# A two-layer decoder on one core: the second and third part of the split queries move from GpSimd to VectorE, with new written orders

## The chip, the core and the metric

The kernel runs on one core of a Trainium2 chip. Five instruction queues work side by side: TensorE (PE in the rows; its weight loads are PEld), VectorE (DVE), ScalarE (ACT), GpSimd (POOL) and SyncE (SP), which here only starts transfers. Each queue runs its instructions strictly in the order in which they were written, and they meet at semaphores: an instruction that waits holds up everything written behind it on its own queue. The metric is the device time of one execution in microseconds, the median of the runs.

## The reference

Eight sequences of 256 rows of width 128 pass through two decoder layers, with a normalised residual step each time:

```
x = x + ssm(layernorm(x))                     # state-space mixer, its own layernorm inside
x = x + cross_attention(layernorm(x), ctx)    # "x0": 16 heads of 8, 64 context rows
x = x + mla_and_moe(layernorm(x))             # "s0": 16 heads of 4 over 256 rows, then 8 experts, top 2
x = x + attention(layernorm(x))               # "s1": 16 query heads of 8, 4 key heads
x = x + cross_attention(layernorm(x), ctx)    # "x1": rotary, 4 key heads
x = x + mlp(layernorm(x))                     # "f": 128 -> 512 -> 128, gelu
```

Scores are softmaxed over the keys, with the row maximum taken off. All of it is float32.

## The kernel before

One program does all eight sequences ("batches" 0 to 7). Each batch is a list of small steps, made by `stream(b)`; batches 0 to 3 run first, interleaved, and batches 4 to 7 take over their buffers (`SLOTS = 4`). A step has a kind, a layer, a batch and a number, and has instructions on one to four engines. `ORDER` gives, for each engine, one character a step: a digit is the next step of that batch that this engine takes part in, a letter a to h the next step of a side list of the batch (scores, values, experts), w to z a step on the context of a pair of batches, and a `+` ahead of a PE step is one matmul of the bf16 identity, 128x512, into a bank that the next step will use. Nothing reads its result. So the order of every queue is written down; no scheduler runs on the chip.

The kinds of step that matter here:

- T1 to T6 ("m"): the state-space mixer. T1 takes moments on VectorE, the inverse deviation on GpSimd (lines 782 to 791) and transposes. T6 ends it: GpSimd forms the residual base (lines 847, 850, 852: two scalings, two additions) and VectorE adds it to TensorE's result (line 1173). Z blanks tiles for the later batches on GpSimd (lines 832 to 841).
- C: the context of a pair. Its keys are split into bf16 parts on GpSimd (lines 753 to 758), transposed by TensorE (line 1573), and copied out by VectorE (line 1220).
- P1, P2, P3: norm, query and key projection, and the split. A float32 query is written as a sum of three bf16 parts, so that the scores can run as bf16 matmuls. P2 ends on VectorE with the bias (line 1235). Part one of P3 is a cast on ScalarE (line 986). Parts two and three, the split proper, stand on GpSimd where `far_split` is true (lines 826, 827, 829) and on VectorE where it is false (the same three operations, lines 1281 to 1284).
- Q: TensorE transposes the split queries (line 1627) in two halves; VectorE or ScalarE copies them to QT (lines 1298, 999).
- A: scores for the maximum (lines 1643, 1648), VectorE reduces them (lines 1307, 1310). M turns the maxima round. S: the scores again, with the maximum folded in, and the exponential on ScalarE (line 1005). V: values (lines 1685, 1694). F1 to F3: division, output projection, residual.
- G and H: the two halves of an expert or of the last MLP (lines 1747, 1760). H ends on VectorE (lines 1387, 1395).

All eight T6 must stand ahead of the first S on TensorE, since both use the same banks: the first S waits until VectorE has emptied them.

Of the kernel before, what the change touches and what calls it, by code (L numbers as in the profile page):

```python
# [81 lines left out]

def far_split(s):

    return s.L in ('x0', 's0', 's1', 'x1')


def is_cross(s):
# [76 lines left out]

ORDER = {
    "PE": (
        "02101324032541654763756w70+06+7402++312+++5ww670+++051x40++0+00a0++30+1aaaa++++1a+++aa101+++1010+0b0bab110+0b0"
        "20+b0000+200000a0w0b0b00aa0xaa2baaa1222aa++212c1aa1c++1cacaaa+1aa1+11aac11ab11a11101bcc0110bb10bbc011bb0b13ab0"
        "b103bb200aa2a202023003b33baad2b2baad3db2b2bc2b0b32dbd01++22d1d212200cd0013cc+00cc31c00cc310002cc21232121b11221"  # L170
        "231ccbbaab1003ccbbccbaabaa300cc00aa3c3a0c0cda33ac33aa23331aa3d2a1a32daa3a3d3d1d31aad11a11dd02dd020d112b3220112"
        "3022cccdb2212ccddccd1d0b11bddd11bb11ddbbbd0b0b013bbca32bb3b2b00ca3abbabb223a223x2b232322b32d1331cd1a2xadda1330"
        "d10302dccdccd2cc02c32120032dcc11122cc033cc3c3cb33c33c+c3c33c1d13bbc3ddbbdd332ddd33d2d3b3bdbd221d2d1dd1ddddd21d"
        "21312323c223+3cc1ccy3cc33c32+++d2++2d33ddd++++222d+y+++++dyd3++3+4342553433443e5455e544e+fee55ffzeeeff4++4f4f+"
        "4f4++55e54++++++4++4444+445444+++e544e4ee4e454ee4e54eef55ee5555ee5e5e+5fee5e5ee55ffe5f5f45f4ff54f7f44ff6ye6fff"
        "74fzfff47ff67447fh66744776hhe5eee4465hhg4eeeh54hge4h5576++5g445475447gg445454457fegfgffee7ee4gf57457f577h67e77"
        "ee67767+7fh4646ee4++4g4h4h4hh7f7ee6677hhh77h5e6e6e6e65h66ee6e66e7e7ghhe55gh+55h4h5hf5g5ghg55h4g5hg466ggf6h64g5"
        "h664ffhff667ggf7ff57g55g4g5g75ffgggfgg4447755ge5777f77hh7fh6eh4e6fhffh774feefhhf67fe67ehfef7+57667756756775647"
        "56476674g7hggg657g464574g55hghgh7hf675hhh776h7gh47fhh5f66ff66h+h6h66h6ff666fhgh6h5hh65g6g5hgg67ggg665gg76657gg"
        "75z7gg5gggggzgg7g77676h76+++667h+hh+h+++6+hh6+6hg76+gg7667gg++++++g+++g7g76++66776666"  # L180
    ),
    "DVE": (
        "23021560514473062741536707w06024123ww50657x40000a11003a11011100b0231100000000b200000000wx0202221c1112211111111"
        "c11011110011110a32aaa2223333aad2aa32222032d01222200001300100300222122b32232bbb00b4b3bb001300330033332331333333"
        "1111110220113021130ccccccc11111151000013ca22003322a2222222x312dd11dxd0d1200dd0d222321321122103333b33333311333b"
        "3233332212111223223c32231cy373332d22332dyy363343524443e545554f4ez55f444455544444444445444444554455555555555555"
        "45544y67z47e677h66777eee56e6hgeee445576444544444g744f7fff7f477f77767777676f446444447f7567767766665666677555555"
        "54555466664664667555475574445557ehhh6h4hh4ehh7676757777655774577744gggg47g557g55gg775f6776774566f6666666665665"
        "56576666777zz577767h66767h666g76667g77666676"
    ),  # L190
    "ACT": (
        "0210132435465767000aa11aa0000abb0202abbaaaa1aaa1aa1cca1aaa1aaaab01bc0c0bbbb00b0bb32b0b0032200002bbbb2ddbbbb0c1"
        "01dd120c3cccc113cc10cc111313c1aa11ccccaaaa3cacaccaad2a31ada2aa2d1aaddd1aa0dddd0222b20222d2b0122ddddbbddbbddbb3"
        "bbb32bb3bb2aacb3bb233b313313caa2103303cccc1c0c300ccd3c3ccccccc3dcbb2ddddddddbb2d12dd1dd2dddd131313cc3cc22dd222"
        "dd334453335eeffee44ff4545e454e5eeee5eeeeefeeeef5eeeeff4ff4ff4ff744f6ff6ff74ffff44445hh4544h54hge754554g755575e"
# [53 lines left out]
def marks(engine, s):  # L249
# [1591 lines left out]
```

## Time and profile before

| | |
|---|---|
| runs | 713.21 us median of 3 (711.94 to 716.18) |
| profiled execution | 713.38 us, span of the core 711.6 us |
| TensorE matmuls busy | 606.1 us, 85% |
| VectorE busy | 480.0 us, 67% |
| ScalarE busy | 440.5 us, 62% |
| GpSimd busy | 253.5 us, 36% |
| granted TensorE clock, mean | 0.969 |

The profiled execution lasts 1.8 us more than the span of its instructions. A busy TensorE is not one at its peak, and a busy share is a mean over stages that have different limits.

### The profile page before, as it was taken

Reading aid. Unit: us, or ns where it says so; the run is one execution under the profiler, and the core shown is the slowest. Engines: PE = TensorE matmul, PEld = TensorE weight load, DVE = VectorE, ACT = ScalarE, POOL = GpSimd, SP = SyncE. Lnnn points to the kernel's source line nnn. Section 1 sums busy time; section 2 is a strip of 40 time slices with the busy share of each in tenths; the row PEclk is TensorE's granted clock in tenths of the full one; section 3 lists DMA queues with packets and bytes.
Section 4 is the critical chain, followed back from the end, with each engine's and each line's share of the span. In section 5 each row is a group of like instructions: output and inputs, shape, how many; then the busy total and the mean of one; then the engine's idle time right before and its main releaser. Section 6 shows DMA issues by size and latency. Waiting matters only on the chain.

```text
span 711.6 us, 13368 instructions
## 1 busy us (share of the span) xinstructions
PE 606.1 (85%) x5031; PEld 415.5 (58%) x5076; DVE 480.0 (67%) x1364; ACT 440.5 (62%) x876; POOL 253.5 (36%) x455
## 2 busy tenths in 40 slices
PE   4775778999999998989877778898999998999776
PEld 1554434586675765865545533586765576865544
DVE  6364586857877767777755567666698866877552
ACT  4610245877887678776634437767778878567433
POOL 5896954243132213250443253303332403321331
PEclk9897999999999999999999999999999999999999
DMA  6700000000000000000000000000000000000000
GB/s 209 271 0 8 1 1 2 1 2 2 1 2 2 1 2 1 9 2 3 9 8 9 17 1 2 2 1 1 2 1 3 2 1 1 2 11 1 9 2 15
DMA packets 11528, 11.05 MB, mean 16 GB/s; under 512 B 4008, under 2 KB 10568, under 8 KB 11208
## 3 DMA queue, kind: packets, MB, share of 16 engines
q1 hardware_dynamic: 11464, 10.20, 4.5%
q8 instruction: 40, 0.66, 0.4%
q14 instruction: 24, 0.20, 0.1%
HBM read 8.86 MB, written 1.07 MB: 14 GB/s over the span
## 4 chain that ended last, share of the span: by engine, by line
PE 53%; DVE 20%; POOL 15%; ACT 7%; issue 3%; DMA 1%; another core or an unknown queue 0%; ACTq 0%; DVEq 0%; POOLq 0%
PE psB L1747 9%; PE psA L1760 8%; PE psO L1694 6%; DVE negmax L1310 5%; PE psB L1668 5%; PE psA L1648 5%; PE psM L1627 3%; POOL qs L827 3%; ACT P L1005 2%; DVE negmax L1307 2%; POOL qs L829 2%; POOL spare L826 2%; DVE QT L1298 2%; POOL rstd L791 1%; PE psM L1720 1%
## 5 line engine op out<-in xcount | busy, mean ns | idle before, releaser
L1005 ACT ACTIVATE P<-psB 128x512 f32<-128x512 f32 x320 | 178.1, 598 | 70.9 <-PE psB L1662 34.6
L1310 DVE TENSOR_REDUCE negmax<-psA 128x2 bf16<-128x512 f32 x256 | 166.0, 689 | 37.1 <-PE psA L1648 22.7
L1668 PE MATMUL psB<-QT,kz_s 128*128 128x256 bf16 x512 | 90.9, 275 | 6.9 <-ACT P L1005 3.1
L1012 ACT ACTIVATE P<-psB,W 128x256 f32<-128x256 f32 x160 | 66.1, 471 | 32.1 <-PE psB L1747 28.6
L1648 PE MATMUL psA<-kz_s,QT 128*128 128x512 bf16 x211 | 75.7, 386 | 10.0 <-DVE negmax L1310 4.9
L1694 PE MATMUL psO<-P,vp 128*32 128x256 f32 x1024 | 69.0, 389 | 1.7 <-ACT P L1005 1.6
L1747 PE MATMUL psB<-xnT,w 128*128 128x256 f32 x256 | 66.1, 390 | 0.1
L1760 PE MATMUL psA<-w,P 128*128 128x128 f32 x512 | 65.8, 277 | 0.2
L1668 PEld LDWEIGHTS psB<-QT,kz_s 128*128 128x128 bf16 x512 | 40.8, 98 | 42.7 <-ACT P L1005 16.9
L784 POOL TENSOR_SCALAR veps<-mv 128x2 f32<-128x2 f32 x40 | 9.0, 226 | 155.0 <-DVE mv L1117 154.4
L1387 DVE SCALAR_TENSOR_TENSOR x<-psA,qf,x 128x128 f32<-128x128 f32 x128 | 38.8, 345 | 37.1 <-PE psA L1760 36.6
L1760 PEld LDWEIGHTS psA<-w,P 128*128 128x128 f32 x512 | 61.7, 192 | 2.1 <-issue 0.6
L1627 PE MATMUL psM<-identb,qs 128*128 128x128 bf16 x448 | 36.2, 222 | 20.9 <-POOL qs L829 20.7
L1307 DVE TENSOR_REDUCE negmax<-psA 128x8 bf16<-128x512 f32 x64 | 41.8, 682 | 15.3 <-PE psA L1643 15.1
L1747 PEld LDWEIGHTS psB<-xnT,w 128*128 128x128 f32 x256 | 46.5, 194 | 6.7 <-ACT P L1005 0.9
L1648 PEld LDWEIGHTS psA<-kz_s,QT 128*128 128x128 bf16 x256 | 24.4, 99 | 37.8 <-DVE negmax L1310 18.5
L946 ACT COPY xnT<-psM 128x256 f32<-128x256 f32 x40 | 14.9, 373 | 50.8 <-PE psM L1495 50.4
L1627 PEld LDWEIGHTS psM<-identb,qs 128*128 128x128 bf16 x448 | 28.5, 99 | 30.2 <-POOL qs L829 26.4
L1298 DVE COPY QT<-psM 128x1024 bf16<-128x1024 bf16 (+1 forms) x48 | 30.7, 641 | 21.7 <-PE psM L1627 21.6
L1694 PEld LDWEIGHTS psO<-P,vp 128*32 128x32 f32 x1024 | 27.4, 110 | 26.9 <-issue 10.2
L782 POOL TENSOR_SCALAR veps<-mv 128x2 f32<-128x2 f32 x16 | 3.1, 191 | 98.4 <-DVE mv L1117 97.8
L826 POOL TENSOR_TENSOR spare<-qf,qs 128x256 f32<-128x256 f32 (+1 forms) x32 | 19.8, 620 | 50.0 <-ACT qs L986 49.8
(252 smaller groups left out, 1205.4 us busy)
## 6 DMA issues: line engine op xcount, KB each, us to landing
P<-decay_rows SPq DMA_DIRECT2D x4, 512.0 KB, 5.9
w<-expert_w SPq DMA_DIRECT2D x2, 1024.0 KB, 10.0
x<-x SPq DMA_DIRECT2D x8, 128.0 KB, 5.4
QT<-spare SPq DMA_DIRECT2D x64, 4.0 KB
y<-base SPq DMA_DIRECT2D x8, 128.0 KB, 1.8
W<-weights SPq DMA_DIRECT2D x1, 940.0 KB, 6.5
rows<-bias_rows SPq DMA_DIRECT2D x1, 680.0 KB, 7.1
wc<-state_out SPq DMA_DIRECT2D x1, 512.0 KB, 9.0
```

What stands on the lines that cost most here:

```text
L1005: act.activation(P[:, p, :, :].rearrange("p a s -> p (a s)"), psB[:, s.u % B_BANKS, :], ACT.Exp, scale=LAYERS[s.L]["scale"]).then_inc(b_dr ...
L1012: ins = act.activation(P[:, p, f, :], psB[:, s.u % B_BANKS, f * S:f * S + S], ACT.Gelu, bias=bias[:, n:n + 1])
L1298: dve.tensor_copy(dst, src).then_inc(misc_drained[m], 1)
L1307: dve.tensor_reduce(maxima(s), ps.rearrange("p (m a c) -> p a m c", a=2, c=C), AX.X, ALU.max, negate=True).then_inc(a_drained[s.a % A_BANK ...
L1310: dve.tensor_reduce(maxima(s), ps.rearrange("p (h c) -> p h c", h=2), AX.X, ALU.max, negate=True).then_inc(a_drained[s.a % A_BANKS], 1)
L1387: ins = dve.scalar_tensor_tensor(x[s.b][:, t, :], ps[:, t * D:t * D + D], gate[j][:, t, s.q:s.q + 1], x[s.b][:, t, :], ALU.mult, ALU.add)
L1627: ins = pe.transpose(bf(m)[:, i * S + t * 128:i * S + t * 128 + 128], qs[L["W"]][previous(s, "P3", s.L).qset][:, h:h + HB, :], identb[:, :])
L1648: ins = pe.matmul(ps, QT[j][:, h // L["HB"], t * 128:t * 128 + 128], keys_of(s)[:, kv:kv + 2, :].rearrange("p h s -> p (h s)"), start=True ...
L1668: ins = pe.matmul(ps[:, i * S:i * S + S], keys_of(s)[:, kv + i, kc * 128:kc * 128 + 128], QT[j][:, h // L["HB"], :], start=True, stop=True)
L1694: ins = pe.matmul(psO[32 * c:32 * c + 32, s.o, u, :], vp[j][:, lo:lo + 32], P[:, sources[2 * kc + c // 2].p, c % 2, :], start=(half == 0 a ...
L1747: ins = pe.matmul(psB[:, s.u % B_BANKS, f * S:f * S + S], w[:, n * 128:n * 128 + 128], src[:, :], start=True, stop=True)
L1760: ins = pe.matmul(psA[:, s.a % A_BANKS, t * D:t * D + D], P[:, g.p, n % 2, t * 128:t * 128 + 128], w[:, k * D:k * D + D], start=(n == 0), ...
```

## The change

`far_split` becomes false in all layers. With it, P3 of each of 32 batch-layers has its second and third part on VectorE and none on GpSimd, and TensorE's Q waits for VectorE's mark in place of GpSimd's. ScalarE's cast stays. All five strings of `ORDER` are written anew: VectorE's has 736 steps for 704, GpSimd's 124 for 140 (in s0 and s1 GpSimd keeps P3 for the keys), and the identity matmuls are 113 for 108 and stand in other places.

```diff
 def far_split(s):
 
-    return s.L in ('x0', 's0', 's1', 'x1')
+    return s.L in ('none',)
...
 ORDER = {
     "PE": (
-        "02101324032541654763756w70+06+7402++312+++5ww670+++051x40++0+00a0++30+1aaaa++++1a+++aa101+++1010+0b0bab110+0b0"
+        "03120124301457645637562w700++26042ww1++34+++007+++5603x17000a500aa1aa1+++aaa10110100b+10bb1+a00+++++00b000b002"
...
     "POOL": (
-        "20153446775302610ww0641711050002x2211133220033331102002201x10140332211221333322y5334y55744644555z6747477666554"
+        "204315762164w0500w374172560001x332111224003313210022x111000332252117633322yy543344554z454777666556447775554446"
```

The two halves that P3 chooses between are these, on GpSimd and on VectorE:

```python
mark(pool.tensor_tensor(rest, q, p1[:, :, 0, :], ALU.subtract))
mark(pool.tensor_tensor(p2, q.unsqueeze(2).broadcast_to([128, T * H, 2, d]), p1[:, :, 0:2, :], ALU.subtract))
pool.tensor_tensor(p3[:, :, 0, :], rest, p2[:, :, 0, :], ALU.subtract).then_inc(far_split_done, 1)
...
mark(dve.tensor_tensor(p2, q.unsqueeze(2).broadcast_to([128, T * H, 2, d]), p1[:, :, 0:2, :], ALU.subtract))
mark(dve.tensor_tensor(rest, q, p1[:, :, 0, :], ALU.subtract))
dve.tensor_tensor(p3[:, :, 0, :], rest, p2[:, :, 0, :], ALU.subtract).then_inc(near_split, 1)
```

On GpSimd, near the start of the program, the bases of the mixer are followed by the split of the first pair's context keys (the kw rows). Before, these rows follow one another (x6 and x1 are batches 6 and 1; kz_s02 and base1 hold their bases; veps0 and rstd0 are P1 of batch 0):

```order
L847 TENSOR_SCALAR kz_s02<-x6,mv6,rstd6 128x128 x2
L850 TENSOR_TENSOR kz_s02<-x6,kz_s02 128x256
L852 TENSOR_TENSOR kz_s02<-kz_s02,rows 128x256
L847 TENSOR_SCALAR base1<-x1,mv1,rstd1 128x128 x2
L850 TENSOR_TENSOR base1<-x1,base1 128x256
L852 TENSOR_TENSOR base1<-base1,rows 128x256
L784 TENSOR_SCALAR veps0<-mv0 128x2
L791 TENSOR_TENSOR rstd0<-veps0,minus_half 128x2
L753 TENSOR_TENSOR kw<-ckf,zero 128x16x24
L755 TENSOR_TENSOR kres<-ckf,kw 128x128
L756 TENSOR_TENSOR kw<-ckf,kw 128x16x2x8
L758 TENSOR_TENSOR kw<-kres,kw 128x16x8
```

In the change, the same place on GpSimd reads:

```order
L847 TENSOR_SCALAR kz_s00<-x4,mv4,rstd4 128x128 x2
L850 TENSOR_TENSOR kz_s00<-x4,kz_s00 128x256
L852 TENSOR_TENSOR kz_s00<-kz_s00,rows 128x256
L753 TENSOR_TENSOR kw<-ckf,zero 128x16x24
L755 TENSOR_TENSOR kres<-ckf,kw 128x128
L756 TENSOR_TENSOR kw<-ckf,kw 128x16x2x8
L758 TENSOR_TENSOR kw<-kres,kw 128x16x8
L847 TENSOR_SCALAR base0<-x0,mv0,rstd0 128x128 x2
L850 TENSOR_TENSOR base0<-x0,base0 128x256
L852 TENSOR_TENSOR base0<-base0,rows 128x256
L847 TENSOR_SCALAR kz_s01<-x5,mv5,rstd5 128x128 x2
```

Before, the context split stands behind all eight bases; in the change it stands behind four (batches 2, 1, 6, 4), ahead of those of 0 and 5. The last two bases, of batches 3 and 7, come later still: behind P1 and the residual base of batch 0 and the second context split, and ahead of the first blanking step Z. Also, the eight T1 now follow one another on GpSimd; before, the base of batch 4 stood ahead of the last two.

On VectorE, near the end of the program, batch 6 is in its last attention (x1). Before, the rotary steps end in qf2, one reduction of batch 7 (negmax3) and the copy of its turned maxima (spare3) follow, and then the copy of the turned queries of batch 6 (QT2), which needs TensorE's transposes and so GpSimd's split:

```order
L1250 TENSOR_TENSOR qf2<-qf2,spare2 128x256
L1307 TENSOR_REDUCE negmax3<-psA 128x2x4
L1301 COPY spare3<-psM 16x128
L1298 COPY QT2<-psM 128x1024
L1307 TENSOR_REDUCE negmax2<-psA 128x2x4 x2
```

In the change:

```order
L1250 TENSOR_TENSOR qf2<-qf2,spare2 128x256
L1301 COPY spare3<-psM 16x128
L1281 TENSOR_TENSOR qs1<-qf2,qs1 128x32x2x8
L1282 TENSOR_TENSOR spare2<-qf2,qs1 128x256
L1284 TENSOR_TENSOR qs1<-spare2,qs1 128x32x8
L1298 COPY QT2<-psM 128x1024
L1307 TENSOR_REDUCE negmax2<-psA 128x2x4 x2
```

The three operations of the split have come in, and the reduction of batch 7 has moved ahead of the projection. The same three rows come in at 32 places of VectorE's queue, between P2 and Q, with 0 to 10 other steps between P2 and them.

## Rows read from the trace of the kernel before

**Rows 1.** The page: busy time, share of the span and instructions of each engine.

```profile
PE 606.1 (85%) x5031; PEld 415.5 (58%) x5076; DVE 480.0 (67%) x1364; ACT 440.5 (62%) x876; POOL 253.5 (36%) x455
```

**Rows 2.** Busy time in a stretch: PE, PEld, DVE, ACT, POOL, granted clock, DMA.

```profile
180.00:240.00 60.00, 56.93 (x480) 38.39 (x485) 47.22 (x132) 46.82 (x98) 16.02 (x28) 1.00 0.01 2
```

**Rows 3.** Waits of PE: what waited, for whom; total us, times, longest.

```profile
PE psM L1627 <- POOL qs L829: 20.7, 17, 2.1
PE psM L1573 <- POOL kw L758: 8.2, 2, 7.7
...
PE psA L1648 <- DVE negmax L1310: 4.9, 17, 0.6
```

**Rows 4.** Timeline of POOL at the start: start, length, instruction.

```profile
24.87 1.65 POOL L847 TENSOR_SCALAR kz_s<-x,mv,rstd 128x128 f32<-128x128 f32 x2
...
32.41 1.65 POOL L847 TENSOR_SCALAR kz_s<-x,mv,rstd 128x128 f32<-128x128 f32 x2
...
55.98 0.72 POOL L852 TENSOR_TENSOR base<-base,rows 128x256 f32<-128x256 f32 x1
...
57.67 0.83 POOL L753 TENSOR_TENSOR kw<-ckf,zero 128x384 bf16<-128x384 f32 x1
...
59.70 0.43 POOL L758 TENSOR_TENSOR kw<-kres,kw 128x128 bf16<-128x128 f32 x1
```

**Rows 5.** Timeline of the other engines, 60 to 77 us; idle before in brackets.

```profile
60.18 1.03 PE L1573 MATMUL psM<-identb,kw 128*128 128x128 bf16 x8 [7.72 <-POOL kw L758]
...
61.25 1.78 DVE L1220 COPY kblk<-psM 64x512 bf16<-64x512 bf16 x4 [7.60 <-PE psM L1573]
...
64.85 0.42 DVE L1162 SCALAR_TENSOR_TENSOR kz_s<-kz_s 128x256 f32<-128x256 f32 x1
...
65.69 0.42 DVE L1167 SCALAR_TENSOR_TENSOR kz_s<-kz_s 128x256 f32<-128x256 f32 x1
...
66.91 0.61 DVE L1235 SCALAR_TENSOR_TENSOR qf<-psM,rstd,rows 128x128 f32<-128x128 f32 x2 [0.79 <-PE psM L1583]
...
71.04 0.62 PE L1627 MATMUL psM<-identb,qs 128*128 128x128 bf16 x8 [1.87 <-POOL qs L829]
...
76.61 0.61 PE L1662 MATMUL psB<-QT,kblk 128*128 128x256 bf16 x4
```

**Rows 6.** POOL's split by line: count, busy us, mean ns, idle before.

```profile
L827 POOL TENSOR_TENSOR qs<-qf,qs 128x512 bf16<-128x512 f32 (+1 forms) x32 | 32.8, 1025 | 0.0
...
L829 POOL TENSOR_TENSOR qs<-spare,qs 128x256 bf16<-128x256 f32 (+1 forms) x32 | 19.8, 620 | 2.5
L826 POOL TENSOR_TENSOR spare<-qf,qs 128x256 f32<-128x256 f32 (+1 forms) x32 | 19.8, 620 | 50.0 <-ACT qs L986 49.8
```

**Rows 7.** Groups by line: VectorE's operations nearest in kind, and the identity matmuls.

```profile
L1310 DVE TENSOR_REDUCE negmax<-psA 128x2 bf16<-128x512 f32 x256 | 166.0, 689 | 37.1 <-PE psA L1648 22.7 <-remote 11.5 <-PE psA L1760 1.7
...
L1485 PE MATMUL psM<-identb 128*128 128x512 bf16 x58 | 19.7, 424 | 0.2
...
L1250 DVE TENSOR_TENSOR qf<-qf,spare 128x256 f32<-128x256 f32 x8 | 3.4, 425 | 0.3
```

**Rows 8.** Timeline of the last two splits, of batches 7 and 6.

```profile
667.61 0.63 PE L1627 MATMUL psM<-identb,qs 128*128 128x128 bf16 x8 [1.50 <-POOL qs L829]
...
679.11 0.83 ACT L986 CAST qs<-qf 128x768 bf16<-128x768 f32 x1 [0.73 <-DVE qf L1250]
...
680.02 0.67 POOL L826 TENSOR_TENSOR spare<-qf,qs 128x256 f32<-128x256 f32 x1 [2.98 <-ACT qs L986]
...
682.60 0.62 PE L1627 MATMUL psM<-identb,qs 128*128 128x128 bf16 x8 [1.89 <-POOL qs L829]
```

**Rows 9.** Timeline at 692 us: VectorE and GpSimd side by side.

```profile
692.58 0.73 POOL L873 TENSOR_TENSOR base<-x,rows 128x256 f32<-128x256 f32 x1
...
692.65 1.43 DVE L1121 TENSOR_SCALAR qf<-x,mv,rstd 128x128 f32<-128x128 f32 x2 [1.13 <-POOL rstd L791]
```

**Rows 10.** The same VectorE operation in the first stage, by line.

```profile
L1121 DVE TENSOR_SCALAR on<-x,mv,rstd 128x128 f32<-128x128 f32 x8 | 2.3, 337 | 0.0
```

More of the change, by code:

```diff
@@ L172 @@
[L172 to L180, printed above, removed]
+        "03120124301457645637562w700++26042ww1++34+++007+++5603x17000a500aa1aa1+++aaa10110100b+10bb1+a00+++++00b000b002"
@@ new lines @@
+        "00200abw0b000aaxa+00+aaa2aaba22212c21+11aa1cc++aaaa1c1aa11aca1b1a11a111c0cb10110b1b30b1b10bcbb31a0b1b00bb200aa"
+        "202023a200333bbaadb2baa2dd3bb2b2cb2b302bdd01+22d1d22120dc03+0cc103c0c001cc3c+00+1cc00122121221b2123b32cc11aabb"
+        "1003ccbbccbaaba3a00c0c0aa3c3a0c0c3daa33caa323331aa3d2a1a332daaa31d3d3d1aad11a11d2d0dd10d022b112232201130c22bdc"
+        "c22ccddccd1d0b11bddd11bb1d1dbbbd0b0b013bbca032bb32bb30acab2bbb32aab232x232322b233132da1cdxa1d2a1dd30130320cdcd"
+        "ccd2cc23c02200213cc1d1122cc033ccb3c3c33c33c+c3c3c3bd1b1c33ddbbdd323ddd332dd3b3bdbd221d21dd1dddddd21d13221323c3"
@@ new lines @@
+        "2+23+cc1ccy3cc3c33+232+d2+++3++dd++++++++2dd22y++d++dyd4+343+3+55+++23433443e54555ee4f4ee++5f+fzee5eff4+++4ff4"
+        "4f45++5+5e4+++++44++444454444++e5+44ee44ee54ee5++e44eef54ee555ee55ee555efe5e5ee55ffe5ff545f4ff547ff44ff+6ye6ff"
+        "7fzf4fff4ff7464777fh66647745eehhe4e4465hhgeeeh546h54gghe7g55+4455474g4745445454f7gef7gfefe4gee77f554f577h67e77"
+        "ee677677fh4ee6446h+h44hh44g7eef7676hh77hh57+ee656ee6h6e66ee6e66e77ghh5eg5h4h55hh5gfg55ghh455g5hg46g6gf6h64g5h6"
+        "6f4h6ff67fggf7ff57g5g54g7g55ffgggfgg444775ge5577f77hh776fhh4ee6hffhf477efefhhf67ee67ffhf7e657+5776576674567754"
@@ L181 @@
+        "6647776gggg6647g5h4574g55hhggh7hf765h7hh767hhg74f5hhf66ff66h+h66h6h6ff666fhghh5h6h65g6g5hgg667ggg56g7g6657gg75"
+        "7+++gzggggggz7gg5g776+++76+6h7+676++hhhh+++++6hh66h++g767g6g6+7gg+++++++gg+7g76+++66776666"
     ),
     "DVE": (
-        "23021560514473062741536707w06024123ww50657x40000a11003a11011100b0231100000000b200000000wx0202221c1112211111111"
-        "c11011110011110a32aaa2223333aad2aa32222032d01222200001300100300222122b32232bbb00b4b3bb001300330033332331333333"
-        "1111110220113021130ccccccc11111151000013ca22003322a2222222x312dd11dxd0d1200dd0d222321321122103333b33333311333b"
@@ L186 @@
[L186 to L189, printed above, removed]
+        "203451027361461075435627w02640ww2074013050x006a0117500a21131011100b0011003000000b0020000002wx2002221c111221111"
@@ new lines @@
+        "111c1111011110110311042aa322aa32333ada2a22a3222302d012222000301000010300222122b2322b33bb00b3bbb300001330033332"
+        "33313313331111112020112013103c0cccccc1171116115000013ca202332022a222223x2212dx1ddd1d01200dd0d23212221311221303"
+        "3b33333333113b3332333322121121232223c3223c313y3332d22332dyy3433435424453e54555f44ez55f444455444544444444544544"
+        "4554445555555555555455544y67z7467e677766h77e6e5ee6hgeee4545744456444g4744447ff7f777ff4f77767777676f4446444476f"
+        "77677675666656666775555554555554666646646674555475574445e557hh6hh4hh4ehh76767757776577457754774gg4gg57g557g55g"
@@ L190 @@
+        "g775f67776764566f666666665666556657666777z7z7577676h6776h6666g76667g77666676"
     ),
     "ACT": (
[L192 to L195, printed above, removed]
@@ L196 @@
-        "ggeeee745765h56e7he6ee6hhhhge6hhhee5eeh5ee6eegh45ghhhhgggf4hhgggfh4gh5ff7ffg47ff7ggggf7fgggg77677f777feeff6f77"
-        "ff67fe6ef7h576654566645h76664644hhhh6hhghh6fhf6hhhhff65ghhhh5gg7gggg5gg75g75gggg7gggg666hh6hh7g7ggg76767666"
+        "0123012434576567000aa11aa0000bba020abb2aaaaaaa1a11acc1aaaa1aaaab01cbc00bb3bb00bb0bb2030b0220000b2bbb2ddbbbb0c1"
+        "d10d120c3cc31cc1cc1cc111031c311aa1ccccaaaa3cacaccaad2a31adaa2a1d2aaddd1aa0ddd2d0222b02210d2b222ddddbbddbbddbb3"
+        "bbb32bb3bb2a3a2bbcb33b31333c1aa0123303cccc1c30c00ccd3c3ccccccccd3bb2ddddddddbb2d12d1ddd2dddd131313cc3cc22dd222"
@@ L198 @@
+        "dd343453335eeffee44ff4554e454e5eeee5eeeefeeeee5feeeeff4ff4ff47ff44f6ffff764ffff44544hh4544h54h5gg47e55475555e7"
+        "g7gee4ee576h556ee7h6eehhh6ghe6hhh5eeeehee56egeh54ghhhhggghf4hgggfhg4hf57fff4g7ff7ggggff7gggg7776f7777fe6efff77"
+        "ff67eeffh67756456656466576664h44hhhh6hhhh6gfhf6hhhhff65ghhhh5gg7gggg5g7g57g5gggg7gggg666hh6hh77gggg76767666"
     ),
     "POOL": (
-        "20153446775302610ww0641711050002x2211133220033331102002201x10140332211221333322y5334y55744644555z6747477666554"
@@ L201 @@
-        "447647755454566577z75766677666"
+        "204315762164w0500w374172560001x332111224003313210022x111000332252117633322yy543344554z454777666556447775554446"
+        "65775z76667766"
     ),
     "SP": (
-        "waabbacacbbddccaadbdbaacxcbdbdc0c1dd2e3yfefeeffhhggeheghfgefehfhf4gg5hhgg76"
+        "waabbacacbbddccaaddbbaaccbdbdxc0c1ddeyf2efeeff3hhggeheghfgfeehfhfgg4hhgg576"
     ),
```

3 lines of the change are left out of this document (removed).

## The prediction

> **What bounds the kernel now.** I read the page first. TensorE's matmuls are busy for 85% of the span, VectorE for 67%, GpSimd for 36% [rows 1]. The table by stretches then shows that this is not one regime. In the body, of which 180 to 240 us stands for the rest, TensorE has work for 56.9 of 60 us while VectorE is busy 47.2 and GpSimd 16.0 [rows 2]: there the program lasts as long as TensorE's list. At the start and at the end TensorE waits. So I read its waits next. The largest is on GpSimd's split of the queries, 20.7 us in 17 waits, none over 2.1; the next is 8.2 us on the split of the context keys, 7.7 of it in one wait; waits for VectorE's reductions come to only 4.9 us [rows 3]. The reader is to see two things: the split is on TensorE's path about every second time, and VectorE, although busier, hardly ever is.
>
> The one wait of 7.7 us is at the start. GpSimd's timeline there has no gap: the last seven T6 bases run from 32.41 to 56.70 us, one after the other, 3.47 us each; then P1 of batch 0, then the context split from 57.67 to 60.13 [rows 4]. TensorE takes it up at 60.18 after 7.72 us of nothing, and VectorE's copy follows after 7.60 [rows 5]. Between 53 and 60 us GpSimd alone works.
>
> **The change, part by part.**
>
> *The order at the start.* This is the largest term, and it has nothing to do with the split. In the change the context split stands behind four bases, not eight. GpSimd's eight T1 end about 3.4 us earlier than 32.4, at 29.0, since the base that stood among them (at 24.87 [rows 4]) comes after. Four bases of 3.47 end at 42.9, the context split (2.46) at 45.4, in place of 60.13. The bases of batches 0 and 5 end at 48.8 and 52.3. VectorE adds batch 0's at about 49.3, and then has the context copies and the second context, which took from 61.25 to 64.85, 3.6 us [rows 5], so it is at 52.9. One more update and the moments of batch 0 (I put them at 1.2 us together) give 54.1; GpSimd's inverse deviation, which filled the 0.97 us between 56.70 and 57.67 [rows 4], gives 55.1. P2 takes 0.61, to 55.7. VectorE then has two T5 of 1.26 us (the first and last of three rows, 64.85 to 66.11 [rows 5]), to 58.2; ScalarE's cast of 0.83 [rows 8] is hidden behind them. The split itself, 1.54 as worked out below, ends at 59.8. So the first Q comes at 59.8 in place of 71.04, 11.2 us sooner.
>
> The first S does not come sooner by as much, as the bases of batches 3 and 7 are late next: GpSimd goes from 55.1 through a residual addition (0.72), the second context split (at most 2.46) and two bases (6.94) to 65.2, and VectorE empties the last bank after that. VectorE's queue between the first Q and this update holds a T5, two copies, a context step, two reductions and three additions; that is some 6.5 us by rows of 0.4 to 0.7 each, so it arrives at about 66.5. The first S is then near 67.5, in place of 76.61 [rows 5]. **Start: -9 us.** Bounds: -5 if late bases hold VectorE up longer, -11 if the gain at Q stays whole. Everything downstream keeps its order to within a few steps, so I carry this to the end.
>
> *The split on VectorE.* GpSimd loses 96 operations, 32.8 + 19.8 + 19.8 = 72.4 us [rows 6], and 8 small fills. One split of the large kind took from 680.02 to 682.60, where TensorE took it up: 2.58 us [rows 8]. On VectorE no such split stands in the trace. The operation of 128x256 float32 with two operands takes 0.425 [rows 7], twice per split. The one of 128x512 lies between 0.425 and twice that, 0.85; I take 0.69, the reduction of 128x512, which is the row of that size [rows 7]. Sum: 0.69 + 0.425 + 0.425 = 1.54 us, with bounds 1.3 and 1.7. So one split is ready 1.0 us sooner, if VectorE is free when the cast ends. VectorE's own load grows by 24 x 1.54 for x0, s1 and x1 plus 8 of half the size for s0, at half the price: 37 + 6 = 43 us.
>
> *What it gives.* Two of TensorE's 17 waits lie in the last 45 us, 1.50 and 1.89 us [rows 8], where little else is left to run. The second one becomes 0.9. The first one was longer because GpSimd had a context split ahead, which VectorE has not; it goes. **End: -2 us**, at most -2.5, at least -0.5. One wait, 1.87 [rows 5], is the first Q, counted above. The other 14 sum to 20.7 - 3.4 - 1.9 = 15.4. With 1.0 us off each, at most 13 us of that go. But VectorE takes its queue in order: the new order has up to ten steps between P2 and the split, two to three on average, reductions of 0.69 as a rule, where GpSimd was idle and waiting. I take half, **-6 us**, with bounds 0 and -13.
>
> *What it costs.* 43 us of VectorE's time, nearly all in the body, and where the split stands straight behind P2, up to 0.83 us of waiting for the cast, with the reductions of other batches queued behind it. TensorE waits for these through two banks of scores. At VectorE's present load that passed on 4.9 us in the whole run [rows 3]; the load goes from 67% to 74%. The price is between nothing (all of it in VectorE's own idle time, 13 us of 60 [rows 2]) and 43 us (each split shifts the reductions and TensorE has nothing else). It is nearer the lower end, as the body has four batches in flight: **+6 us**, about a seventh.
>
> *The identity matmuls.* Five more at 0.424 [rows 7]: 2.1 us if they lie on the path, nothing where they fill a wait. **+1 us.**
>
> *GpSimd and VectorE side by side.* At 692.65 two scalings take 1.43 us while GpSimd adds from 692.58 on [rows 9]; in the first stage one takes 0.337 [rows 10], so two would be 0.67. Each lost 0.38. GpSimd keeps 253.5 - 72.4 = 181 us [rows 1, 6], a quarter of the time; a quarter of 96 operations at 0.38 is 9 us on VectorE. The 72.4 us that leave GpSimd no longer disturb VectorE's other work. These two I take as equal, so **0**.
>
> The Trainium skill, page "SBUF — State Buffer", section "Who interferes with whom", says that a VectorE operation with two inputs in SBUF and a GpSimd operation that reads SBUF exclude each other, the later one waiting for the whole of the earlier. By that rule the split, which has two such inputs, would be slowed on VectorE in a way that a sum of undisturbed rows does not hold; rows 9 agree that the two engines slow each other, for an operation with one tensor input.
>
> **Sum.** -9 - 2 - 6 + 6 + 1 = -10 us against the profiled execution of 713.4 us, which is 0.2 above the median of the runs: **703.5 us**.
>
> **The rivals.**
>
> *Full gain.* VectorE absorbs the 43 us in its idle time, and TensorE's Q waits shrink by the whole 1.0 us. For it: 4.9 us of waits for reductions in all. Against it: reductions stand ahead of most splits. -9 - 2 - 13 + 0 = -24, so about 690 us.
>
> *VectorE becomes the bound (slower).* In the stretches where VectorE reduces the 16 score tiles of a batch in a row, a split of 1.54 us and a wait for the cast push all of them, TensorE finds both score banks full, and ScalarE's exponentials come late in turn. To end over 0.5% above 713.4, the body must pass on 16 + 3.6 = 20 us, nearly half of the 43, to TensorE. At two thirds, 28 us, the time is 713.4 - 9 - 2 - 6 + 1 + 28, about 725. For it: VectorE is at 47.2 of 60 in the body. Against: waits of 4.9 us at that load.
>
> *The two engines exclude each other.* If all 96 operations meet GpSimd and lose 0.38 us, VectorE carries 43 + 36 = 79 us; at half of it passed on, 713.4 - 16 + 40 = 737 us. For it: rows 9. Against: GpSimd is busy a quarter of the time.
>
> *It comes to nothing.* The start gains 5, the waits for Q move to VectorE's queue (no gain there), the end gains 1, and 6 us of load pass on: 713.4 - 5 - 1 + 6 = 713. For it: the body is bound by TensorE's list, which the change does not shorten.
>
> **Chances and range.** The forecast, 697 to 709.5: 0.51. Full gain, below 697: 0.20. Nothing: 0.14. VectorE the bound: 0.12. Exclusion: 0.03. A measurement of this kernel tells 0.5%, about 3.5 us, from no change; so faster 0.71, same 0.14, slower 0.15. The range goes from 691 to 718, and leaves out the far ends of the full gain (some 0.06) and most of the slower cases (0.12); the likeliest case alone is 697 to 709.5.
>
> **What would show it.** The context transposes of TensorE (line 1573) should start near 45 us, not 60; the first Q near 60, the first S near 67 to 68. The split on VectorE (lines 1281 to 1284) should take 0.69, 0.425 and 0.425. TensorE's waits at line 1627 should fall from 20.7 to some 10 us, now on VectorE, and those for reductions rise by a few. It is wrong if the first S is not early, if the early start is lost again before 300 us, or if TensorE's share of the stretches in the body falls below 93%.

## The result, and the profile after

The change takes 682.05 us (median of 4 runs, 681.58 to 683.45), the kernel before 713.05 (median of 4, 711.94 to 716.18): a ratio of 0.956, 95% interval 0.953 to 0.960. It is 31 us faster. The direction was forecast, the size was not: 703.5 us was predicted, and the time lies 9 us below the low end of the range.

The page of the change (busy time of each engine) answers to [rows 1]:

```profile
PE 598.3 (88%) x5035; PEld 408.1 (60%) x5081; DVE 516.1 (76%) x1468; ACT 436.9 (64%) x874; POOL 187.2 (28%) x351
```

VectorE carries 36 us more, GpSimd 66 less. TensorE is busy 8 us less, though it has the same matmuls and five more: its granted clock is 0.985 on the mean, before 0.969. The rest of the 31.7 us of span is idle time of TensorE.

Its waits (what waited, for whom; total us, times, longest) answer to [rows 3]:

```profile
PE psA L1648 <- DVE negmax L1310: 5.7, 23, 0.6
...
PE psM L1606 <- POOL kn L758: 3.3, 3, 2.2
...
PE psM L1627 <- DVE qs L1284: 2.4, 3, 0.9
```

The waits for the split fell from 20.7 us in 17 to 2.4 in 3, and those for the reductions rose by 0.8. The start, as a timeline of several engines, answers to [rows 4, 5]:

```profile
41.10 1.01 POOL L753 TENSOR_TENSOR kw<-ckf,zero 128x384 bf16<-128x384 f32 x1
...
46.76 0.61 PE L1573 MATMUL psM<-identb,kw 128*128 128x128 bf16 x8
...
55.43 0.60 DVE L1235 SCALAR_TENSOR_TENSOR qf<-psM,rstd,rows 128x128 f32<-128x128 f32 x2
...
58.71 0.69 DVE L1281 TENSOR_TENSOR qs<-qf,qs 128x512 bf16<-128x512 f32 x1
...
60.25 1.03 PE L1627 MATMUL psM<-identb,qs 128*128 128x128 bf16 x8
...
67.72 0.76 PE L1662 MATMUL psB<-QT,kblk 128*128 128x256 bf16 x4 [0.46 <-DMA QT<-spare]
```

The start came as forecast: the first Q at 60.25 (forecast 59.8), the first S at 67.72 (67.5). To see where the rest comes from, set each Q of the change beside the same Q of before. The lead is 10.8 us at the first, 9.3 at the eighth (104.34 beside 113.64) and still 9.5 at 264.91. Then it grows: 16.7 at 328.74, 23.0 at 395.76, 28.4 at 480.70, where the first wave of batches runs out and the second comes in. It stays near 28 up to 614, and 31.7 stand at the end. In the two waves themselves, nothing is gained.

So the largest part of the gain, 18.8 us, falls in the change of the waves. This is that whole stretch, from the same Q to the same Q, of before and then of the change (length; busy PE, PEld, DVE, ACT, POOL; granted clock), and TensorE's waits for the split in it:

```profile
274.42:509.05 234.63, 200.22 (x1638) 137.44 (x1651) 156.62 (x442) 147.16 (x274) 69.28 (x119) 0.96 0.02 5
264.91:480.70 215.79, 192.78 (x1647) 133.15 (x1659) 165.53 (x460) 143.19 (x271) 46.09 (x85) 1.00 0.02 5
```
```profile
PE psM L1627 <- POOL qs L829: 9.5, 8, 2.1
...
PE psM L1627 <- DVE qs L1284: 1.6, 2, 0.9
```

TensorE is busy 7.4 us less there, at the higher clock, and idle 11.4 us less (34.4 before, 23.0 after); the waits for the split fell by 7.9 of these 11.4. A part of the stretch shows the clock best:

```profile
387.64:418.75 31.11, 25.38 (x196) 16.65 (x197) 15.72 (x44) 14.21 (x27) 13.58 (x26) 0.89 0.06 14
```
```profile
368.55:395.76 27.21, 22.54 (x199) 15.20 (x199) 17.34 (x47) 14.17 (x28) 3.29 (x6) 1.00 0.05 12
```

Three more matmuls take 2.8 us less: before, the clock was at its lower level for part of this stretch. In slices of 20 us the kernel before shows 0.91 to 0.97 in seven slices from 260 us on; the change shows 1.00 in every slice from 100 us to the end.

VectorE's split by line and shape (count, busy us, mean ns, idle before) answers to [rows 6, 7]:

```profile
L1281 DVE TENSOR_TENSOR qs<-qf,qs 128x512 bf16<-128x512 f32 x24 | 17.1, 712 | 2.4 <-ACT qs L986 2.2
...
L1282 DVE TENSOR_TENSOR spare<-qf,qs 128x256 f32<-128x256 f32 x24 | 10.6, 441 | 0.0
L1284 DVE TENSOR_TENSOR qs<-spare,qs 128x256 bf16<-128x256 f32 x24 | 10.2, 426 | 0.8
...
L1281 DVE TENSOR_TENSOR qs<-qf,qs 128x256 bf16<-128x256 f32 x8 | 4.1, 507 | 1.2 <-issue 1.2
L1282 DVE TENSOR_TENSOR spare<-qf,qs 128x128 f32<-128x128 f32 x8 | 4.0, 496 | 0.0
L1284 DVE TENSOR_TENSOR qs<-spare,qs 128x128 bf16<-128x128 f32 x8 | 3.8, 475 | 0.3
```

The large split takes 1.58 us (forecast 1.54), the small one of s0 1.48 (forecast 0.77). VectorE waited only 2.2 us for the casts of the large splits: at most places the cast is over when the turn of the split comes. By the order of the rows, each cast ends at most 2.7 us before its split begins.

### The profile page after: what moved, and what is told of

Its sections match the earlier page's. It is cut to its first block, busy times and chain, and to the rows that moved or that the text cites. A ratio compares the mean times of both kernels' runs of the same rounds, so it can differ in the third digit from the quotient of the medians.

```text
span 679.9 us, 13366 instructions
## 1 busy us (share of the span) xinstructions
PE 598.3 (88%) x5035; PEld 408.1 (60%) x5081; DVE 516.1 (76%) x1468; ACT 436.9 (64%) x874; POOL 187.2 (28%) x351
## 4 chain that ended last, share of the span: by engine, by line
PE 55%; DVE 27%; ACT 7%; POOL 7%; issue 3%; DMA 1%; another core or an unknown queue 0%; ACTq 0%; DVEq 0%; POOLq 0%
PE psA L1760 10%; PE psB L1747 8%; DVE negmax L1310 8%; PE psO L1694 7%; PE psB L1668 5%; PE psA L1648 4%; ACT P L1005 3%; PE psM L1627 2%; DVE negmax L1307 2%; PE psO L1685 2%; DVE QT L1298 1%; PE psM L1720 1%; PE psA L1643 1%; POOL rstd L791 1%; PE psM L1495 1%
## 5 line engine op out<-in xcount | busy, mean ns | idle before, releaser
L1668 PEld LDWEIGHTS psB<-QT,kz_s 128*128 128x128 bf16 x512 | 40.6, 98 | 42.3 <-ACT P L1005 17.5
L1747 PEld LDWEIGHTS psB<-xnT,w 128*128 128x128 f32 x256 | 45.4, 190 | 7.0 <-ACT P L1005 1.1
L986 ACT CAST qs<-qf 128x768 bf16<-128x768 f32 (+1 forms) x32 | 24.0, 754 | 11.9 <-DVE qf L1235 5.4
```

What stands on the lines that cost most here:

```text
L1668: ins = pe.matmul(ps[:, i * S:i * S + S], keys_of(s)[:, kv + i, kc * 128:kc * 128 + 128], QT[j][:, h // L["HB"], :], start=True, stop=True)
L1747: ins = pe.matmul(psB[:, s.u % B_BANKS, f * S:f * S + S], w[:, n * 128:n * 128 + 128], src[:, :], start=True, stop=True)
```

## The experiments

Three theories stood at first. *The split*: it is quicker on VectorE, and that is worth its place anywhere. *The orders*: the gain lies in the new strings. *The clock*: the identity matmuls, priced at +1 us, hold TensorE's clock and are worth far more. The runs of before beside the experiments had medians of 711.8 to 713.3 us.

**The two halves, each alone.** Old orders with the split on VectorE, and new orders with it on GpSimd (the diff is that of the first, cut):

```diff
-    return s.L in ('x0', 's0', 's1', 'x1')
+    return s.L in ('none',)
...
-        "20153446775302610ww0641711050002x2211133220033331102002201x10140332211221333322y5334y55744644555z6747477666554"
+        "20153446775302610ww64171050002x2111322003333110202201x10403322112133322y533y5744644555z47477666554476477554456"
```

> The old written orders, with parts two and three of the split on VectorE in all layers (as many steps behind P2 as in the change, GpSimd's 16 steps of x0 and x1 left out). Theory 'the split': the short split on VectorE removes most of TensorE's 20.7 us of waits at the transposes of the queries, wherever it stands, and VectorE's 36 us more are absorbed: 695 to 703 us. Rival 'the orders': the split in the old queue pushes the reductions behind it, and what is gained at the transposes is lost there: 711 to 725 us.

> The new written orders with the split left on GpSimd in all layers (its 16 steps of x0 and x1 put where GpSimd stood at that time in the trace of the change). Theory 'the split': only the earlier start of 9 to 10 us is left, and the waits for GpSimd are back: 701 to 707 us. Rival 'the orders': most of the gain stays, 683 to 692 us.

The split alone made it slower, by more than either theory had: 732.95 us (730.09 to 737.65), ratio 1.032, interval 1.026 to 1.038. The orders alone made it a little faster: 702.93 us (698.29 to 705.99), ratio 0.987, 0.982 to 0.993. Together they give 31 us, apart +21 and -9: this is no sum. TensorE's and VectorE's waits in the first of the two runs:

```profile
PE psM L1627 <- DVE qs L1284: 15.0, 9, 3.2
PE psA L1648 <- DVE negmax L1310: 9.7, 17, 2.4
```
```profile
DVE qs L1281 <- ACT qs L986: 9.1, 11, 3.4
```

In the old queue the split is at the wrong time: eleven times VectorE stands still for the cast, nine times TensorE still waits for the split, up to 3.2 us, and the waits for reductions double [rows 3]. This comes near the rival in which VectorE becomes the bound; what of it is load is asked below. With the new orders and GpSimd, TensorE's waits for the split are back:

```profile
PE psM L1627 <- POOL qs L829: 17.8, 18, 2.9
```

So in the new orders the split's place on VectorE is worth 21 us (702.9 to 682.05). The four runs spread over 7.7 us, and the trace is that of the fastest, 698.29: it is 16.6 us behind the change, at a clock of 0.980. The places of GpSimd's steps in that run were chosen from the trace of the change, not tuned.

**In which layers.** The change with the split back on GpSimd in two kinds of layers:

```diff
-    return s.L in ('none',)
+    return s.L in ('s0', 's1')
```

(and `('x0', 'x1')` in the other run)

> The change with the split of the layers s0 and s1 back on GpSimd (VectorE loses 16 of 32 splits, 24.5 us; order otherwise as in the change). Theory 'load': where TensorE's list is the bound the split on GpSimd cost nothing (between 120 and 290 us the new orders ran as fast with it), and VectorE's 24.5 us are given back at 0.6 each: 668 to 678 us, faster than the change. Rival 'chain': each later split is paid for: 686 to 696 us.

> The change with the split of the layers x0 and x1 on GpSimd (at the places that it had in the run with the new orders and the whole split on GpSimd), that of s0 and s1 on VectorE. All splits on GpSimd cost 21 us, those of s0 and s1 alone 4.5. Theory 'added up': 16 us are left for x0 and x1, 695 to 701 us. Rival 'not added up': each half is covered while the other is quick, 684 to 692 us.

Measured 686.60 (685.55 to 687.52) and 696.83 (696.62 to 697.40): 4.6 and 14.8 us, which add up to 19.3 of 20.9. TensorE's waits for GpSimd's split, first of the one, then of the other:

```profile
PE psM L1627 <- POOL qs L829: 5.2, 8, 1.0
```
```profile
PE psM L1627 <- POOL qs L829: 13.3, 10, 3.4
```

The price of each version goes with what TensorE waits at the transposes: 5.2, 13.3 and 17.8 us of waits stand beside 4.6, 14.8 and 20.9 us of medians (3.9, 15.7 and 16.6 us of span in the executions that have these waits). With x0 and x1 on GpSimd, the loss comes in three places: 5 us by the third Q, 8 us between 290 and 440 us, 3 us at the end. The 24.5 us of VectorE that the first version saves bought nothing that can be seen.

**The start by itself.** New orders up to the first S, old ones behind it, all with GpSimd's split; and the reverse, the change with the old orders up to the first S. The identity matmuls of the start go with it. The diff is that of the first, cut.

```diff
-        "20153446775302610ww0641711050002x2211133220033331102002201x10140332211221333322y5334y55744644555z6747477666554"
+        "204315762164w050w037641711050002x2211133220033331102002201x10140332211221333322y5334y55744644555z6747477666554"
```

> The new orders of all engines up to the first S, then the old orders; split on GpSimd throughout. The term 'start' of the prediction, by itself: the first S near 68 us in place of 76.6, and 9 us carried to the end, so 704 us (bounds 702 to 708). Rival: the lead is lost again before the end, 711 to 713 us.

> The change with the old orders of all engines up to the first S (the context split behind eight bases; VectorE's first split as many steps behind P2 as in the change), the new ones from there on. Theory 'start carries': the first Q is near 71 us, the lead of 9 to 10 us is missing up to the end, 689 to 694 us. Rival 'start is worth nothing': as in the run with the new start alone, 681 to 685 us.

The start alone gave nothing: 711.75 us (707.79 to 716.32), ratio 1.0005, 0.997 to 1.004. Taken out of the change it cost 11.9 us: 693.93 (693.37 to 694.31). In the first run the lead of 11.0 us at the first Q is 4.6 at the third and 3.1 from the sixth up to 274 us. Five microseconds of it, and the same stretch of the change:

```profile
75.00:80.00 5.00, 1.25 (x10) 0.38 (x11) 0.00 (x0) 2.34 (x4) 4.87 (x11) 0.63 0.00 0
```
```profile
75.00:80.00 5.00, 4.06 (x38) 2.98 (x37) 4.21 (x13) 0.74 (x2) 4.88 (x8) 1.00 0.01 3
```

GpSimd works there almost without a pause, blanking tiles and then splitting queries, while TensorE has work for 1.25 us and VectorE does nothing at all: the gap of [rows 4, 5] has only moved some 18 us on. Two runs asked whether GpSimd's order is to blame. One carries the new orders to the first S of batch 1, one moves two of GpSimd's steps forward (the diff, beside the run with the start alone):

```diff
-        "204315762164w050w037641711050002x2211133220033331102002201x10140332211221333322y5334y55744644555z6747477666554"
+        "204315762164w050w037164171050002x2211133220033331102002201x10140332211221333322y5334y55744644555z6747477666554"
```

> As the run with the new orders up to the first S of batch 0, but with the new orders up to the first S of batch 1 (some 10 us later); split on GpSimd throughout. The lead of 11 us at the first Q had shrunk to 3.1 us at the eighth. Theory 'junction': GpSimd's order just behind the start (the inverse deviation of batch 1 ahead of the second blanking, 8.5 us sooner in the change) carries the lead, so it is 5 to 9 us at the eighth Q, and the time 703 to 707 us. Rival: the lead needs the orders of the whole stage, it is 3 us at the eighth Q again, and the time 708 to 712 us.

> As the run with the new start alone, with two steps of GpSimd moved forward behind it: the inverse deviation of batch 1 ahead of two blanking steps (7.2 us earlier), and the split of batch 1 ahead of a third. Theory 'order': GpSimd's order held the lead back, the third Q comes near 74 us in place of 79.8, the lead at the eighth is 6 to 9 us, and the time 703 to 707 us. Rival 'amount': GpSimd is full up to 93 us with the splits on it, whatever the order, the lead at the eighth Q is again 3 to 4 us and the time 708 to 712 us.

The long head took 716.88 us (714.90 to 719.77). It does not answer its question: the blanking fell behind two later steps, and one new wait ate the lead.

```profile
PE psM L1606 <- POOL kn L758: 14.3, 1, 14.3
```

The second took 711.65 (709.63 to 713.22), with a lead of 0.9 us at the eighth Q. That is the rival: with the query splits of the first batches on it, GpSimd has too much to do here, in whichever order these two steps stand (busy 35.3 of the 40 us from 55 to 95 in the run with the start alone). In the change the first three splits, 2.5 + 2.5 + 1.6 us by GpSimd's rows, are not there, and the key split of s0 ends at 84.5 us, with the start alone at 91.0.

**The identity matmuls.** Four runs take them all away behind the first S, or exchange their places, in the change and in the kernel before:

```diff
-        "2+23+cc1ccy3cc3c33+232+d2+++3++dd++++++++2dd22y++d++dyd4+343+3+55+++23433443e54555ee4f4ee++5f+fzee5eff4+++4ff4"
+        "23dd2dd22yddyd434335523433443e54555ee4f4ee5ffzee5eff44ff44f4555e444444454444e544ee44ee54ee5e44eef54ee555ee55ee"
```

> The change without the 103 identity matmuls that stand behind the first S (the results do not use them). Theory 'clock': the change has no dip of the granted clock between 100 us and the end where the kernel before had seven 20-us slices at 0.91 to 0.97, and the identity matmuls at the change of the waves are what holds it; without them dips come back near 350 to 420 us and the time is 686 to 694 us. Rival 'filler': they lie on the path at about 0.2 to 0.4 us each in part and hold nothing, 672 to 682 us, with the clock as it was.

> The kernel before without the 92 identity matmuls behind the first S. Theory 'as in the change': more and deeper dips of the granted clock, 724 to 730 us. Rival 'not needed': before had dips in spite of them, and taking them out changes nothing, 711 to 717 us.

> The kernel before with the identity matmuls where the change has them (the same numbers ahead of the same steps), nothing else changed. Theory 'places': since taking them all out of the change cost 14 to 15 us, their places are a part of the gain by themselves, and the dips of the granted clock between 260 and 500 us go: 702 to 708 us. Rival 'fit': they hold the clock only where TensorE waits in the new orders; dips stay: 710 to 716 us.

> The change with the identity matmuls where the kernel before had them (108 in place of 113). Theory 'places': dips come back at the change of the waves and the time is 686 to 692 us. Rival 'number': only that there are some matters, 680 to 684 us.

Without them the change takes 697.06 us (695.61 to 697.43), 15 more; the kernel before 719.36 (718.74 to 720.69), 6.6 more, between what the two theories gave. Two slices of the change without them, and then with them (the granted clock is the third number from the end):

```profile
80.00:100.00 20.00, 13.70 (x82) 6.80 (x82) 16.23 (x36) 8.24 (x17) 9.17 (x17) 0.74 0.00 1
400.00:420.00 20.00, 16.01 (x89) 7.28 (x88) 17.21 (x39) 10.67 (x20) 5.81 (x9) 0.66 0.00 1
```
```profile
80.00:100.00 20.00, 14.29 (x93) 7.01 (x93) 17.53 (x41) 9.46 (x19) 10.97 (x18) 0.91 0.01 1
400.00:420.00 20.00, 16.72 (x131) 7.80 (x132) 16.80 (x32) 12.56 (x27) 4.88 (x7) 1.00 0.00 1
```

With the places of before the change takes 689.80 (686.72 to 693.32), 7.8 more; its runs of 686.7 and 686.8 us have clocks of 0.989 and 0.985, those of 692.8 and 693.3 have 0.978 and 0.975. So not all of the 7.8 is the clock: at the mean clock of the change, 0.985, the first of these runs is still 5.1 us behind it. The old orders with the new places take 713.23 (710.61 to 715.72), ratio 1.001, 0.999 to 1.003: nothing. That fits places which are worth something only where TensorE waits in that very order; no run shows it place by place.

**VectorE's load.** 64 reductions, whose results nothing uses, behind the 32 splits of the change; then behind the copies of the turned queries, in the change and in the kernel before (the diff is that of the first, cut):

```diff
                     dve.tensor_tensor(p3[:, :, 0, :], rest, p2[:, :, 0, :], ALU.subtract).then_inc(near_split, 1)
+                    for n in range(2):
+                        dve.tensor_reduce(extra[:, 2 * spent.pop():][:, 0:2], rows[:, 0:512].rearrange('p (a k) -> p a k', a=2), AX.X, ALU.max, negate=True)
```

> The change with two more reductions of 128x512 on VectorE right behind each of the 32 splits (64 reductions of some 0.6 to 0.7 us, 38 to 44 us in all, results not used): the load that the split put on VectorE, a second time. Theory 'room': in the new orders VectorE has idle time where the split stands and passes on less than a third: 684 to 695 us. Rival 'VectorE at its limit': two thirds or more go to TensorE, 708 to 725 us.

> The change with the same 64 reductions (41 us on VectorE, results not used), but each pair right behind VectorE's copy of the first half of the turned queries, in place of right behind the split and so ahead of that copy; there they cost 24.7 us of span. Theory 'chain': what costs is the time that each batch's chain from the projection to the turned queries takes, and behind the copy the same load costs less than half of that: 684 to 694 us. Rival 'load': VectorE has no room, wherever it stands: 702 to 709 us.

> The kernel before with the same 64 reductions at the same place, right behind the copy of the first half of the turned queries; split on GpSimd as before. It shows what VectorE's load alone costs in the old orders, without the split. Theory 'load': as much as the split alone cost there, 728 to 738 us. Rival 'room': VectorE at 67% takes it in, 712 to 721 us, and the loss of the split alone came from where it stood in the queue.

```profile
L1288 DVE TENSOR_REDUCE extra<-rows 128x2 bf16<-128x512 f32 x64 | 40.7, 676 | 0.0
```

706.47 us (705.61 to 707.79), 708.02 (706.75 to 709.19) and 725.67 (724.34 to 729.08): 40.7 us of work cost 24.4, 26.0 and 12.9 us. In the change some 0.6 of an added microsecond reach the end, at either place, and in the first of the runs the loss grows evenly from the first batch to the last; in the old orders 0.32 do. So of the 21 us that the split alone cost there, some 16 (0.32 x 50) can be load; how much of them is load and how much the place is not shown. The theory that VectorE has room in the new orders is wrong, for work that the order was not written with.

**Load off VectorE.** The remainder of the split of x0 and x1 on GpSimd, beside VectorE's first operation; and the first copy of the turned queries of s0 and s1 on ScalarE:

```diff
-                    mark(dve.tensor_tensor(rest, q, p1[:, :, 0, :], ALU.subtract))
+                    if not is_cross(s):
+                        mark(dve.tensor_tensor(rest, q, p1[:, :, 0, :], ALU.subtract))
                     settle()
+                    if is_cross(s) and ahead(far_split_done, s.after["far_split_done"]):
+                        dve.wait_ge(far_split_done, s.after["far_split_done"])
...
-        return ("PE", "ACT") if s.q == 1 and not is_cross(s) else ("PE", "DVE")
+        return ("PE", "ACT") if not is_cross(s) else ("PE", "DVE")
```

> The change with one of the three operations of the split of x0 and x1 (the remainder, 0.44 us on VectorE, 0.62 to 0.67 on GpSimd) on GpSimd beside VectorE's first one of 0.71 us; VectorE's last one then waits for both. VectorE loses 16 x 0.44 = 7 us, the split gets no later. Theory 'load': 0.6 of that is given back, 676 to 680 us. Rival 'GpSimd is late': GpSimd reaches its part late or slows VectorE beside it, and VectorE stands still with its queue behind: 684 to 692 us.

> The change with the copy of the first half of the turned queries of s0 and s1 on ScalarE in place of VectorE: VectorE loses 8 x 0.42 + 8 x 0.68 = 8.8 us, ScalarE gains 8 x 0.59 + 8 x 1.02 = 12.8 us, and the copy itself takes 0.17 to 0.33 us longer. Theory 'load': 0.6 x 8.8 = 5 us less, 675 to 679 us. Rival 'chain': the copy waits in ScalarE's queue behind exponentials, 684 to 695 us.

Both were slower than the change: 692.38 us (691.87 to 694.50) and 694.35 (691.98 to 694.49). VectorE's waits, of the first and of the second:

```profile
DVE qs L1281 <- POOL spare L823: 10.6, 9, 2.1
```
```profile
DVE negmax L1311 <- remote: 16.1, 16, 3.1
```

In both kernels the lines are numbered a little differently (L1281 of the first is the last operation of the split, L1311 of the second the reduction). In the first, nine waits for GpSimd of 10.6 us stand beside a loss of 10.3. In the second, VectorE waits 16.1 us ahead of its reductions, where the change had 4.1; the row does not say for which engine, and what cost the 12.3 us stays open.

**More identity matmuls.** Six more ahead of the first P2 and five ahead of the first K of s0, in two waits of the start:

```diff
-        "03120124301457645637562w700++26042ww1++34+++007+++5603x17000a500aa1aa1+++aaa10110100b+10bb1+a00+++++00b000b002"
+        "03120124301457645637562w700++26042ww1++34+++0++++++07+++5603x17000a500aa1aa1+++aaa10110100b+10bb1+a+++++00++++"
```

> The change with 11 more identity matmuls, in two waits of TensorE of its first 100 us: 6 ahead of P2 of batch 0 in x0 and 5 ahead of its K in s0. Theory 'clock': the granted clock, 0.52 from 55 to 60 us, 0.80 to 65 and 0.66 from 85 to 90, stays at 1.00 there, and the time is 677.5 to 680.5 us. Rival 'path': they lie on the path themselves or the dips stay, 681.5 to 686 us.

684.18 us (683.28 to 685.71), 2.1 slower. At the second place the dip of the clock went; at the first it only moved, the first Q came 1.8 us later, and another dip stands between 630 and 645 us, where the change has none. No version that was run beats the change.

## Why the prediction was wrong

**The stretch that was left out: "180 to 240 us stands for the rest".** The prediction named the start and the end as the places where TensorE waits. In the change of the waves TensorE of before works 200 of 235 us, 85% and not 95, and has 9.5 of its 20.7 us of waits for the split. There 18.8 of the 31.7 us of span were gained; the sum had no term for it beyond shares of the -6 and the +6. With the new orders and the split on GpSimd the same stretch takes this (length; busy time; clock):

```profile
268.86:491.64 222.78, 196.25 (x1661) 133.81 (x1659) 151.50 (x421) 143.01 (x271) 69.90 (x120) 0.99 0.02 5
```

So in that execution some 12 of the 18.8 us come without the move of the split, and the other 7 with it. The change with the old places of the identity matmuls takes 217.4 us there in its trace, only 1.7 more; so most of the 12 seems to be the orders themselves, but no run shows that by itself.

**The start, "-9", right in size, wrong in what it hangs on.** The first Q and the first S were met within 0.5 us, the first in part by luck: by the rows of GpSimd the context split ended at 43.75 (forecast 45.4), and TensorE took it up only at 46.76. In the change the start is worth 11.9. But the sentence "it has nothing to do with the split", and the one that carries the lead to the end because the order downstream is the same, failed: ahead of the old orders it is worth nothing, since GpSimd, full with blanking and splits, is waited for 18 us later. With the new orders throughout and the split on GpSimd 5.6 us of the lead stand at 265 us, in the change 9.5: a part of it hangs on the move of the split, a part on the orders behind the start.

**The waits for Q, "I take half, -6", and VectorE's load, "+6": the terms that failed.** Their sum was 0; in the new orders the move is worth 21 us. With the new orders the waits fell from 20.7 to 2.4 us, all but whole, not by half; and the three versions with splits put back on GpSimd lost 0.9 to 1.2 times the waits that came back. The bound of "1.0 us off each wait", 13 us, was also too small, as a split that is ready when TensorE comes ends the whole wait, not its difference. I counted "up to ten steps between P2 and the split" and did not ask whether the cast is over by then, and whether TensorE has already come. VectorE's waits of 2.2 us and TensorE's of 2.4 say that in the new orders the cast is mostly over when the split's turn comes, and the split mostly done when TensorE comes. With the old orders the same edit left 15.0 us of waits and doubled those for the reductions. Half lay between two cases, and the order of the queue decides which one it is.

**The load itself, "43 us", nearly right.** The rows sum to 49.7 us, 5.7 of the excess in s0 (below). VectorE's busy time on the page rose by 36.1 only. Summed by count and mean length its operations rose by 45 us (544 to 589): the others took some 5 us less (the 16 scalings of line 1121 into qf went from 649 to 507 ns each), and the remaining 8 are that operations which overlap in the record count once on the page. So the two effects of the engines side by side, which the prediction took as equal, came out near equal. Its price, "a seventh", stays open: added to the finished order it is 0.6, yet the versions with less load show no gain from that. No run rewrites the order around another load, so what 36 us cost in an order written for them cannot be told.

**The identity matmuls, "+1": failed, with its sign.** In these orders their new places are worth 7.8 us, of which the clock is only a part, and all of them 15. I priced what they occupy and gave the clock no term, though the mean of 0.969 stood in the table. TensorE's busy time, 7.8 us less for the same work and five matmuls more, is the nearest row to what the clock gave back in the whole change.

**The end, "-2": right in kind, small.** The last split went from 2.58 us and a wait of 1.89 [rows 8] to these rows of the change, a wait of 0.86; the lead grew by 3.3 us from 614 us on.

```profile
650.19 0.69 DVE L1281 TENSOR_TENSOR qs<-qf,qs 128x512 bf16<-128x512 f32 x1 [0.22 <-ACT qs L986]
...
651.74 0.62 PE L1627 MATMUL psM<-identb,qs 128*128 128x128 bf16 x8 [0.86 <-DVE qs L1284]
```

**The rivals.** *Full gain* (690) was the nearest; with -8 for the places of the identity matmuls it would come to 682, which is a sum made afterwards and shows nothing. *VectorE becomes the bound* (725) is nearest to what happens with the old orders (733). The parts taken out one by one, 11.9 + 20.9 + 7.8, sum to 40.6 and not 31: they overlap, and a sum of independent terms does not hold that.

## What to carry to other kernels

A move of work to a busier engine has no price without the order of that engine's queue: look whether the moved operation stands where its input is ready and the engine behind it has not come yet, and if so take the whole wait off; if not, count the standstill of everything behind it. A head start is worth only what the next full queue behind it leaves, so follow each engine past the gap before carrying a lead to the end. Look at every stretch of the table before one stands for the rest: here the largest gain lay between the two ends, where one wave of work runs out and the next comes in. Give the clock a term of its own: filler matmuls can be worth more than they occupy, but their place counts with the order that they stand in, and eleven more in two waits of the start lost 2 us.

## What the runs showed of the hardware

- Filler matmuls hold the granted clock: taking them away brought its mean from 0.985 to 0.944 in the change and from 0.969 to 0.933 in the kernel before. Without 103 of them the change shows 0.74 at 80 to 100 us and 0.66 at 400 to 420, that is, the lower of its two levels (1.2 and 2.4 GHz) for half or more of the slice; with them 0.91 and 1.00. Ahead of the second fall, from 385 to 400 us, TensorE was busy 9.8 of 15 us without them; in the change, where the clock did not fall, 11.5 of these 15.
- The scatter of a kernel's runs can go with the clock: the new orders with GpSimd's split ran from 698.3 us at 0.980 to 706.0 at 0.968; the change stays within 2 us, at 0.985 to 0.990.
- VectorE's two-input subtractions stretch beside GpSimd's. In s0 the query split can run beside the key split. It does so at five of eight places of the change and takes 1.58 to 1.84 us there; at the other three, with GpSimd idle, it takes 0.91 or 0.92. One of the five, and the same two operations undisturbed (in the run of the split alone):

```profile
82.80 0.51 POOL L755 TENSOR_TENSOR kres<-kf,kn 128x128 f32<-128x128 f32 x1
82.93 0.54 DVE L1282 TENSOR_TENSOR spare<-qf,qs 128x128 f32<-128x128 f32 x1
83.28 0.71 POOL L756 TENSOR_TENSOR kn<-kf,kn 128x256 bf16<-128x256 f32 x1
83.50 0.64 DVE L1284 TENSOR_TENSOR qs<-spare,qs 128x128 bf16<-128x128 f32 x1
```
```profile
166.40 0.28 DVE L1282 TENSOR_TENSOR spare<-qf,qs 128x128 f32<-128x128 f32 x1
166.72 0.29 DVE L1284 TENSOR_TENSOR qs<-spare,qs 128x128 bf16<-128x128 f32 x1
```

VectorE's operation ends some 0.15 us after GpSimd's, each time, and takes about twice as long as alone. The Trainium skill, page "SBUF — State Buffer", section "Who interferes with whom", says that an operation of VectorE with two inputs in SBUF and one of GpSimd that reads SBUF shut each other out, the later one waiting for the whole of the earlier. These rows agree in that VectorE ends after GpSimd; how much of its own 0.28 us runs beside GpSimd they do not show, as only 0.15 are left behind it. The forecast of half price for s0 (0.77 us, measured 1.48 on the mean) missed this, and 0.14 us of the undisturbed price.
